# Four q/k buffers with the rotated sum in place, two remainder buffers, and an unpadded router weight in an attention, MoE and FFN kernel

## The chip, the cores and the metric

The kernel runs on one core of one Trainium2 chip, in one launch. The metric is the device time of one execution in microseconds (us), weights and inputs read from HBM and the output written back to it.

## The reference, cut to what matters

The input x has 4 batches of 1024 rows of 256 float32 values. Each row is normalised (`xn`), and two branches run on `xn`: a transformer block with a mixture of experts, and a gated FFN whose output gates it.

```
xn  = layernorm(x)
h   = rmsnorm(xn) * attn_norm_w
q, k, v = h @ w_q, h @ w_k, h @ w_v          # 16 query heads, 4 key/value heads, 16 wide
q, k = rope(q), rope(k)
y   = xn + softmax(causal(q k^T / 4)) v @ w_o
hm  = rmsnorm(y) * moe_norm_w
top 2 of softmax(hm @ gate_w) over 8 experts, their weights made to sum to 1
s   = y + sum over the two of weight * (silu(hm w1_e) * (hm w3_e)) w2_e
g   = silu(((silu(xn gw^T * gs) * (xn uw^T * us)) dw^T) * ds)     # 704 wide, ternary gw, uw, dw
out = x + s * g
```

The rotation takes pairs (a, b) of a head's 16 values to (a cos - b sin, a sin + b cos).

## The kernel before, in words

Each engine has its own instruction list, and semaphores tie the lists together (`wait_ge` on one engine, `then_inc` on another). An engine works its list strictly in order, so an instruction that waits holds all that stands behind it. SyncE (SP) issues all DMAs, also in order.

**Setup.** Weights go through five staging slots (`stage_w`). SP loads them in the order of the list `staged`: wqkv, fgate, fup, fdown, wo, wgate, wg1, wu3, wd2. From each, ScalarE makes a rounded high half (`high`, L753) and VectorE the low remainder (`low`, L946 and L948); a slot is loaded again once the low half from it is done. The router weight `wgate` is 256 x 8. It is held padded to 256 x 128: GpSimd zeroes its slot (L658) behind all its other setup work, SP waits for that (L531) before it issues the load of wgate, and wg1, wu3 and wd2 stand behind it in SP's list. Among the `low` steps VectorE also finds out whether the FFN weights have any low part (L973, L977); SP copies that row (`low_row`, L508), VectorE reduces it to a flag (L980) after `low` of wg1, and TensorE loads the flag and takes one of two branches. Here the low parts are zero, and the shorter branch runs.

**A batch.** Four times the same body: first 12 FFN steps j (two chunks of 512 rows, six blocks of 128 of the 768 padded FFN columns), with the making of q and k threaded through steps 0 to 5; then attention; then 16 expert steps (two chunks, eight experts). Late in the FFN steps the first score blocks for the softmax maxima start (`early_steps`, from j = 6).

**The making of q and k.** The 1024 rows are 8 tiles of 128. For tile i:

- TensorE `project(i)`: q, k and v into one PSUM bank. Waits for the taking of tile i - 1.
- ScalarE `take_qkv(i)` (L780, L781): q and k, scaled, to `qk`, v to `vt`.
- GpSimd `rope(i)` (L677): `ra` = qk times cos, two instructions. VectorE `rope(i)` for tiles i and i + 1 together: eight products with sin into `rb` (L1013), then two sums `rb` = ra + rb (L1019).
- TensorE `turn_parts(i)` (L1313): three transposes of the sum into a second PSUM bank. Waits for the sum and for `part_rest(i - 1)`.
- The split of each value into three bf16 parts in `qkT`: ScalarE `part_hi(i)` (L787) rounds the bank; VectorE `part_rest(i)` (L1026) puts the remainder into `rr`; ScalarE `part_mid(i)` (L793) rounds that; VectorE `part_low(i)` (L1032) stores what is left.

When tiles 0 to 3 have their low part, SP issues 18 copies (L575, L577) that stack the bf16 parts of chunk 0 into `ks` and `qs`; the first 12 of them are what the first score products wait for. Tiles 4 to 7 follow with 18 more.

`qk`, `ra` and `rr` have two, two and one buffer, `rb` four. So `take_qkv(i)` waits for both rotations of tile i - 2, and `part_rest(i)` for `part_low(i - 1)`. The lists of one FFN step j, for 1 <= j <= 3, are:

```
TensorE: gate(j) turn_parts(2j-2) project(2j+2) up(j) turn_parts(2j-1) project(2j+3) down(j-1)
ScalarE: part_hi(2j-2) take_qkv(2j+2) part_mid(2j-2) silu(j) part_hi(2j-1) take_qkv(2j+3) hd_hi(j) part_mid(2j-1)
VectorE: part_low(2j-3) part_rest(2j-2) rope(2j, 2j+1) product(j) part_low(2j-2) part_rest(2j-1)
GpSimd:  rope(2j+2) rope(2j+3) hd_lo(j)
```

There, silu(j) is L821, product(j) is L1097, hd_hi(j) is L830 and hd_lo(j) is L713. Projections end at tile 7, so step 3 has none, and part_low(2j-3) starts at j = 2.

**The router product.** For each batch and chunk, `lg` (L1277) multiplies `wgate` as the stationary operand, 128 columns of which 120 are zero, with 512 columns of `hmT`: six matmuls in fp32r, in halves. ScalarE takes the first 8 rows of the result (L852).

Of the kernel before, what the change touches and what calls it, by code (L numbers as in the profile page):

```python
# [7 lines left out]
P = 128  # L8
F32 = mybir.dt.float32
F32R = mybir.dt.float32r  # L10
BF16 = mybir.dt.bfloat16
ALU = mybir.AluOpType
# [11 lines left out]
TILES = L // P  # L24
# [153 lines left out]
def build(nc, x, w_q, w_k, w_v, w_o, attn_w, moe_w, gate_w, w1, w3, w2,  # L178
# [20 lines left out]
    with ctx:  # L199
# [17 lines left out]
        wd2 = pair("wd2", [P, NE, D])  # L217
        wgate = pair("wgate", [P, KD, P])
        fgate = pair("fgate", [P, KD, FIP])
# [45 lines left out]
        def shared(*stages):  # L265

            made, sizes = [], []
            for stage in stages:
# [25 lines left out]
            [("ao", [P, TILES, D], F32), ("ot", [P, 2, CH], F32)],  # L294
            [("qk", [P, 2, QK], F32), ("ra", [P, 2, QK], F32), ("rb", [P, 4, QK], F32),
             ("rr", [P, 3, P], F32)])
        low_row = sgf[0:1, 0, 0:P]
# [108 lines left out]
            ("wo", wo, KD * D, None),  # L406
            ("wgate", wgate, KD * P, "norm_m"),
            ("wg1", wg1, KD * NE * INTER, "norm_m"),
# [67 lines left out]
        def _(sp):  # L476
# [26 lines left out]
            for n, (name, _, cols, _) in enumerate(staged):  # L503
# [16 lines left out]
                elif name in ("fgate", "fup"):  # L520
                    v = s.rearrange("p (k n) -> p k n", k=KD)
                    w = fg_w if name == "fgate" else fu_w
                    sp.dma_start(v[:, :, 0:FI], w.rearrange("(k p) n -> p k n", p=P)).then_inc(i, 16)
                elif name == "fdown":
                    v = s.rearrange("p (m n) -> p m n", m=FM)
                    sp.dma_start(v[:, 0:FM - 1, :], fd_w[0:(FM - 1) * P, :].rearrange("(m p) n -> p m n", p=P)).then_inc(i, 16)
                    sp.dma_start(v[0:FI - (FM - 1) * P, FM - 1, :], fd_w[(FM - 1) * P:FI, :]).then_inc(i, 16)
                elif name == "wo":
                    sp.dma_start(s.rearrange("p (k n) -> p k n", k=KD), w_o.rearrange("(k p) n -> p k n", p=P)).then_inc(i, 16)
                elif name == "wgate":  # L530
                    sp.wait_ge(consts, 4)  # L531
                    sp.dma_start(s.rearrange("p (k n) -> p k n", k=KD)[:, :, 0:NE],
                                 gate_w.rearrange("(k p) n -> p k n", p=P)).then_inc(i, 16)
                elif name in ("wg1", "wu3"):
                    w = w1 if name == "wg1" else w3
                    v = s.rearrange("p (k e n) -> p k e n", k=KD, e=NE)
                    for k in range(KD):
                        sp.dma_start(v[:, k, :, :], w[:, k * P:(k + 1) * P, :].rearrange("e p n -> p e n")).then_inc(i, 16)
                else:
                    sp.dma_start(s.rearrange("p (e n) -> p e n", e=NE), w2.rearrange("e p n -> p e n")).then_inc(i, 16)  # L540
# [62 lines left out]
        def _(pool):  # L603
# [52 lines left out]

            pool.wait_ge(w_lo_done, SLOT_OF["wgate"] + 1)
            nc.gpsimd.memset(stage_w[:, SLOT_OF["wgate"], 0:KD * P], 0.0).then_inc(consts, 1)  # L658
            pool.wait_ge(w_lo_done, len(staged))
            pool.wait_ge(small_in, 16 * 7)  # L660

            def body(b):
# [8 lines left out]
                def rope(i):  # L671
# [3 lines left out]
                    cos = cos_t[:, i, :].rearrange("p (a r h) -> p a r h", a=1, h=1)  # L675
                    for o, s in zip(blocks(ra[:, i % 2, :]), blocks(qk[:, i % 2, :])):
                        last = nc.gpsimd.tensor_tensor(o, s, cos.to_broadcast(list(o.shape)), ALU.mult)  # L677
# [62 lines left out]
        def _(act):  # L740
# [31 lines left out]
            def body(b):  # L772
                def take_qkv(i):
                    act.wait_ge(qkv_ps.sem, qkv_ps.at(b, i + 1))
                    if i >= 2:
                        act.wait_ge(ra_done.sem, ra_done.at(b, i - 1))
                        act.wait_ge(rb_done.sem, rb_done.at(b, i - 1))
                    if i == 0:
                        act.wait_ge(ratt_done.sem, ratt_done.at(b, 0))
                    nc.scalar.activation(qk[:, i % 2, :], ps_spare[:, 0, 0:QK], ACT.Copy, scale=ratt[:, i:i + 1])  # L780
                    nc.scalar.activation(vt[:, i, :, 0:HD],  # L781
# [9 lines left out]
                def part_mid(i):  # L791
                    act.wait_ge(pr_done.sem, pr_done.at(b, i + 1))
                    nc.scalar.activation(qkT[:, 3:6, i * P:(i + 1) * P], rr[:, :, :], ACT.Copy)\  # L793
                        .then_inc(pmid_done.sem, 1)
# [109 lines left out]
        def _(dve):  # L904
# [76 lines left out]
            dve.wait_ge(small_in, 16 * 7)  # L981
            dve.wait_ge(consts, 4)

            def body(b):
# [15 lines left out]
                def rope(i):  # L1000

                    pair = ((i, 0), (i + 1, 1))
                    if i >= 4:
                        dve.wait_ge(parts_ps.sem, parts_ps.at(b, i - 2))
                    for n, s in pair:

                        sn = sin_t[:, n, :].rearrange("p (a e two h) -> p a e two h", a=1, two=2, h=1)
                        dve.wait_ge(qkv_out.sem, qkv_out.at(b, n + 1))
                        for dst, src in zip(blocks(rb[:, n % 4, :]), blocks(qk[:, s, :])):
                            dst, src = (v.rearrange("p a (e two) h -> p a e two h", two=2) for v in (dst, src))  # L1010
# [5 lines left out]
                    for n, s in pair:  # L1016
                        dve.wait_ge(ra_done.sem, ra_done.at(b, n + 1))
                        dve.wait_ge(rb_done.sem, rb_done.at(b, n + 1))
                        nc.vector.tensor_tensor(rb[:, n % 4, :], ra[:, s, :], rb[:, n % 4, :], ALU.add)\  # L1019
                            .then_inc(rope_done.sem, 1)  # L1020

                def part_rest(i):
                    dve.wait_ge(phi_done.sem, phi_done.at(b, i + 1))
                    if i:
                        dve.wait_ge(parts_out.sem, parts_out.at(b, i))
                    nc.vector.tensor_tensor(rr[:, :, :], ps_spare[:, 1, 0:3 * P].rearrange("p (a t) -> p a t", a=3),  # L1026
                                            qkT[:, 0:3, i * P:(i + 1) * P], ALU.subtract).then_inc(pr_done.sem, 1)

                def part_low(i):
                    dve.wait_ge(pmid_done.sem, pmid_done.at(b, i + 1))  # L1030
                    t = slice(i * P, (i + 1) * P)
                    nc.vector.tensor_tensor(qkT[:, 6:9, t], rr[:, :, :], qkT[:, 3:6, t], ALU.subtract)\  # L1032
                        .then_inc(parts_out.sem, 1)
# [50 lines left out]

                for j in range(CHUNKS * FM):
                    if 2 <= j <= TILES // 2 + 1:
                        part_low(2 * j - 3)
                    if 1 <= j <= TILES // 2:
                        part_rest(2 * j - 2)
                    if 2 * j < TILES:  # L1090
# [179 lines left out]
        def _(pe):  # L1270
# [27 lines left out]
            def body(b, whole):  # L1298
# [9 lines left out]
                def turn_parts(i):  # L1308
# [3 lines left out]
                    for n, at in enumerate((0, P, QK - P)):  # L1312
                        last = nc.tensor.transpose(ps_spare[:, 1, n * P:(n + 1) * P], rb[:, i % 4, at:at + P],  # L1313
                                                   ident[:, :])
# [50 lines left out]
                def pe_side(steps):  # L1365
                    for kind, *at in steps:
# [36 lines left out]
                        elif kind == "lg":  # L1403
                            c, = at
                            pe.wait_ge(hmlo_done.sem, hmlo_done.at(b, (c + 1) * KD))
                            three(side("lg", c), wgate, hmT, lambda a, k: a[:, k, :],
                                  lambda a, k: a[:, k, c * CH:(c + 1) * CH], range(KD)).then_inc(lg_ps.sem, 1)
# [247 lines left out]
```

## Time and profile before

| | |
|---|---|
| median of 3 runs | 1211.27 us (1210.34 to 1211.84) |
| profiled execution | 1210.49 us; its span 1208.6 us |
| mean granted TensorE clock | 0.993 |
| busy, TensorE / VectorE / ScalarE / GpSimd | 89% / 71% / 48% / 28% of the span |
| batches (first projection) | at 44.0, 338.9, 626.6 and 913.6 us |

The span runs from the first to the last instruction of the profiled execution. Its own time is 1.9 us longer than its span. A batch takes about 288 us, of which the first 37 us are the steps with the making of q and k.

### The profile page before, as it was taken

Reading aid. Unit: us, or ns where it says so; the run is one execution under the profiler, and the core shown is the slowest. Engines: PE = TensorE matmul, PEld = TensorE weight load, DVE = VectorE, ACT = ScalarE, POOL = GpSimd, SP = SyncE. Lnnn points to the kernel's source line nnn. Section 1 sums busy time; section 2 is a strip of 40 time slices with the busy share of each in tenths; the row PEclk is TensorE's granted clock in tenths of the full one; section 3 lists DMA queues with packets and bytes.
Section 4 is the critical chain, followed back from the end, with each engine's and each line's share of the span. In section 5 each row is a group of like instructions: output and inputs, shape, how many; then the busy total and the mean of one; then the engine's idle time right before and its main releaser. Section 6 shows DMA issues by size and latency. Waiting matters only on the chain.

```text
span 1208.6 us, 18882 instructions
## 1 busy us (share of the span) xinstructions
PE 1074.2 (89%) x6848; PEld 651.5 (54%) x6880; DVE 854.8 (71%) x1908; ACT 582.0 (48%) x905; POOL 342.0 (28%) x569
## 2 busy tenths in 40 slices
PE   1488999999998999899998999989999899999997
PEld 1455334358875434337886543435887543433786
DVE  7678887655677888845666888864566788884565
ACT  3451664653344456573426266565334445657342
POOL 6233311122542231122434231112254223112242
PEclk9999999999999999999999999999999999999999
DMA  5465000000119100000024700000011910000002
GB/s 140 116 74 59 2 2 1 19 18 1 53 53 117 17 2 1 2 19 18 18 84 57 80 2 2 1 19 13 6 53 53 112 22 2 1 1 19 19 18 70
DMA packets 49918, 41.31 MB, mean 34 GB/s; under 512 B 9824, under 2 KB 49312, under 8 KB 49824
## 3 DMA queue, kind: packets, MB, share of 16 engines
q1 hardware_dynamic: 49824, 40.08, 18.5%
q8 instruction: 56, 0.92, 0.3%
q14 instruction: 38, 0.31, 0.1%
HBM read 19.74 MB, written 4.19 MB: 20 GB/s over the span
## 4 chain that ended last, share of the span: by engine, by line
PE 64%; DVE 19%; ACT 5%; issue 4%; DMA 3%; SPq 3%; POOL 2%; DVEq 0%; ACTq 0%; POOLq 0%
PE ps_main L1277 18%; PE ps_acc L1277 11%; PE ps_spare L1339 10%; PE ps_acc L1537 10%; PE ps_main L1511 7%; DVE mxa L1042 6%; PE ps_spare L1277 2%; ACT pexp L878 2%; DMA qs<-qkT 2%; DVE sgf L1097 2%; DVE mxb L1042 2%; PE ps_spare L1343 2%; PE ps_spare L1361 1%; SPq L575 1%; DVE qkT L1032 1%
## 5 line engine op out<-in xcount | busy, mean ns | idle before, releaser
L878 ACT ACTIVATE pexp<-ps_main 128x1024 f32<-128x1024 f32 (+3 forms) x384 | 293.0, 809 | 191.3 <-PE ps_main L1511 189.0
L1042 DVE TENSOR_REDUCE mxa<-ps_spare 128x1 f32<-128x512 f32 (+3 forms) x432 | 271.7, 665 | 59.4 <-PE ps_spare L1343 32.0
L1339 PE MATMUL ps_spare<-ks,qs 96*128 96x512 bf16 (+3 forms) x768 | 226.7, 334 | 44.9 <-DVE mxa L1042 32.9
L723 POOL TENSOR_SCALAR_AFFINE_SELECT pexp<-pexp 128x256 f32<-128x256 f32 x256 | 103.3, 409 | 422.9 <-ACT pexp L878 420.5
L1339 PEld LDWEIGHTS ps_spare<-ks,qs 96*128 96x128 bf16 x768 | 73.4, 97 | 224.5 <-DVE mxa L1042 118.1
L1511 PE MATMUL ps_main<-qs,ks 99*128 99x512 bf16 (+3 forms) x768 | 175.8, 327 | 4.2 <-ACT pexp L878 4.0
L1537 PE MATMUL ps_acc<-pexp,vt 128*32 128x512 f32 (+3 forms) x1536 | 164.4, 500 | 0.7 <-POOL pexp L723 0.7
L731 POOL TENSOR_TENSOR gu_lo<-sgm,gu_hi 128x512 fp32r<-128x512 f32 x64 | 83.1, 1298 | 205.1 <-ACT gu_hi L897 205.1
L1042 DVE TENSOR_REDUCE mxb<-ps_spare 128x1 f32<-128x384 f32 (+3 forms) x176 | 109.3, 639 | 29.5 <-PE ps_spare L1343 26.8
L897 ACT ACTIVATE gu_hi<-sgm 128x512 fp32r<-128x512 f32 x64 | 40.4, 632 | 166.0 <-DVE sgm L1258 166.0
L1511 PEld LDWEIGHTS ps_main<-qs,ks 99*128 99x128 bf16 x768 | 63.8, 98 | 68.1 <-ACT pexp L878 33.2
L713 POOL TENSOR_TENSOR hd_lo<-sgf,hd_hi 128x512 fp32r<-128x512 f32 x48 | 61.3, 1277 | 137.5 <-ACT hd_hi L830 137.5
L1343 PE MATMUL ps_spare<-causal,identb 128*128 128x128 bf16 x512 | 100.0, 222 | 0.0
L1277 PE MATMUL ps_acc<-wd_hi,gu_hi 128*128 128x256 f32 x256 | 81.8, 319 | 0.0
L1277 PE MATMUL ps_acc<-wd_hi,gu_lo 128*128 128x256 f32 x256 | 71.6, 280 | 0.0
L1277 PE MATMUL ps_acc<-wd_lo,gu_hi 128*128 128x256 f32 x256 | 71.6, 280 | 0.0
L1254 DVE TENSOR_TENSOR sgm<-ps_main,sgm 128x512 f32<-128x512 f32 x64 | 43.9, 686 | 25.8 <-PE ps_main L1277 17.2
L1537 PEld LDWEIGHTS ps_acc<-pexp,vt 128*32 128x32 f32 x1536 | 31.6, 108 | 49.1 <-issue 36.1
L830 ACT ACTIVATE hd_hi<-sgf 128x512 fp32r<-128x512 f32 x48 | 30.3, 631 | 57.7 <-DVE sgf L1097 57.7
L1277 PE MATMUL ps_spare<-wqkv_hi,xnT_hi 128*128 128x384 f32 x64 | 25.5, 398 | 32.9 <-issue 22.1
L1343 PEld LDWEIGHTS ps_spare<-causal,identb 128*128 128x128 bf16 x512 | 50.9, 99 | 6.0
L1277 PE MATMUL ps_main<-hmT_hi,wg_hi 128*128 128x512 f32 x128 | 53.9, 421 | 0.0
(218 smaller groups left out, 2084.2 us busy)
## 6 DMA issues: line engine op xcount, KB each, us to landing
xr<-in_L_attn_x_dram SPq DMA_DIRECT2D x100, 128.0 KB, 2.1
qs<-qkT SPq DMA_DIRECT2D x96, 128.0 KB, 7.8
out_dram<-x SPq DMA_DIRECT2D x16, 256.0 KB, 2.3
ks<-qkT SPq DMA_DIRECT2D x48, 64.0 KB, 6.7
stage_w<-in_L_attn_w_dram SPq DMA_DIRECT2D x4, 512.0 KB, 6.3
stage_w<-in_L_attn_w_dram SPq DMA_DIRECT2D x1, 1024.0 KB, 6.4
stage_w<-in_L_ffn_gate_w_dram SPq DMA_DIRECT2D x1, 704.0 KB, 5.9
stage_w<-in_L_ffn_up_w_dram SPq DMA_DIRECT2D x1, 704.0 KB, 7.3
```

The lines of the kernel that those rows point to most:

```text
L713: nc.gpsimd.tensor_tensor(hd_lo[:, j % 2, :], sgf[:, j % 2, :], hd_hi[:, j % 2, :].bitcast(F32), ALU.subtract).then_inc(flo_done.sem, 1)
L723: nc.gpsimd.affine_select(out=v, in_=v, compare_op=ALU.is_ge, fill=0.0, base=0, pattern=[[0, 2], [1, P]], channel_multiplier=-1)\
L731: nc.gpsimd.tensor_tensor(gu_lo[:, n % 3, :], sgm[:, n % 2, :], gu_hi[:, n % 3, :].bitcast(F32), ALU.subtract).then_inc(mlo_done.sem, 1)
L878: nc.scalar.activation(pexp[:, n % 4, :, 0:w], ps_main[:, 2 * pr:2 * pr + 2, 0:w], ACT.Exp, scale=SCALE).then_inc(exp_done.sem, 1)
L897: nc.scalar.activation(gu_hi[:, n % 3, :], sgm[:, n % 2, :], ACT.Copy).then_inc(mhi_done.sem, 1)
L1042: last = nc.vector.reduce_max(dst, ps_spare[:, bank_of(s), 0:nj * kn].rearrange("p (j n) -> p j n", j=nj), AX_X)
L1254: nc.vector.tensor_tensor(sgm[:, s, :], ps_main[:, 2 + s, :], sgm[:, s, :], ALU.mult)\
L1277: ins = nc.tensor.matmul(out_ap, a_sel(a[x], k), b_sel(bb[y], k), start=first and n == 0, stop=last and n == len(todo) - 1, skip_group_che ...
L1339: ins = nc.tensor.matmul(o, qs[0:SROWS, c, g * GH + j, (qt - c * CT) * P:(qt - c * CT + 1) * P], ks[0:SROWS, g, k0:k0 + kn], start=True, s ...
L1343: ins = nc.tensor.matmul(o[:, kn - P:kn], identb[:, :], causal[:, :], start=False, stop=True, skip_group_check=True)
L1511: ins = nc.tensor.matmul(ps_main[:, 2 * pr + j, 0:w], ks[0:SROWS + MROWS, g, kt * P:(kt + 1) * P], qs[0:SROWS + MROWS, c, g * GH + 2 * pr ...
L1537: ins = nc.tensor.matmul(ps_acc[j * VW:(j + 1) * VW, h % 2, q0:CH], vt[:, kt, g, :], pexp[:, (2 * n + j // 2) % 4, j % 2, 0:CH - q0], star ...
```

## The change

`qk` gets four buffers and the rotated sum goes back into `qk`; `rb` has two. `take_qkv(i)` waits for the transposes of tile i - 4 in place of both rotations of tile i - 2. VectorE's rope waits for its own earlier sums in place of transposes. `rr` gets two buffers, so `part_rest(i)` waits for `part_low(i - 2)`, and `part_rest(2j-2)` now stands ahead of `part_low(2j-3)` on VectorE. The router weight is held as 256 x 8: no zeroing on GpSimd, no wait for it on SP, narrower halves, and products with 8 stationary columns.

```diff
-        wgate = pair("wgate", [P, KD, P])
+        wgate = pair("wgate", [P, KD, NE])
...
-            [("qk", [P, 2, QK], F32), ("ra", [P, 2, QK], F32), ("rb", [P, 4, QK], F32),
-             ("rr", [P, 3, P], F32)])
+            [("qk", [P, 4, QK], F32), ("ra", [P, 2, QK], F32), ("rb", [P, 2, QK], F32),
+             ("rr", [P, 2, 3, P], F32)])
...
-            ("wgate", wgate, KD * P, "norm_m"),
+            ("wgate", wgate, KD * NE, "norm_m"),
...
-                    sp.wait_ge(consts, 4)
-                    sp.dma_start(s.rearrange("p (k n) -> p k n", k=KD)[:, :, 0:NE],
+                    sp.dma_start(s.rearrange("p (k n) -> p k n", k=KD),
...
-            pool.wait_ge(w_lo_done, SLOT_OF["wgate"] + 1)
-            nc.gpsimd.memset(stage_w[:, SLOT_OF["wgate"], 0:KD * P], 0.0).then_inc(consts, 1)
...
-                    if i >= 2:
-                        act.wait_ge(ra_done.sem, ra_done.at(b, i - 1))
-                        act.wait_ge(rb_done.sem, rb_done.at(b, i - 1))
+                    if i >= 4:
+                        act.wait_ge(parts_ps.sem, parts_ps.at(b, i - 3))
...
-                    nc.scalar.activation(qk[:, i % 2, :], ps_spare[:, 0, 0:QK], ACT.Copy, scale=ratt[:, i:i + 1])
+                    nc.scalar.activation(qk[:, i % 4, :], ps_spare[:, 0, 0:QK], ACT.Copy, scale=ratt[:, i:i + 1])
...
-                    if i >= 4:
-                        dve.wait_ge(parts_ps.sem, parts_ps.at(b, i - 2))
+                    if i:
+                        dve.wait_ge(rope_done.sem, rope_done.at(b, i))
...
-                        nc.vector.tensor_tensor(rb[:, n % 4, :], ra[:, s, :], rb[:, n % 4, :], ALU.add)\
+                        nc.vector.tensor_tensor(qk[:, n % 4, :], ra[:, s, :], rb[:, s, :], ALU.add)\
...
-                    if i:
-                        dve.wait_ge(parts_out.sem, parts_out.at(b, i))
+                    if i >= 2:
+                        dve.wait_ge(parts_out.sem, parts_out.at(b, i - 1))
...
+                    if 1 <= j <= TILES // 2:
+                        part_rest(2 * j - 2)
                     if 2 <= j <= TILES // 2 + 1:
                         part_low(2 * j - 3)
-                    if 1 <= j <= TILES // 2:
-                        part_rest(2 * j - 2)
...
-                            three(side("lg", c), wgate, hmT, lambda a, k: a[:, k, :],
+                            three(side("lg", c)[0:NE, :], wgate, hmT, lambda a, k: a[:, k, :],
```

The other lines follow from these: `part_mid`, `part_low` and the transposes read the new buffers, and VectorE waits for three constants in place of four.

## Rows read from the trace of the kernel before

**Rows 1.** The page: busy us of each engine, share of the span, instructions.
```profile
PE 1074.2 (89%) x6848; PEld 651.5 (54%) x6880; DVE 854.8 (71%) x1908; ACT 582.0 (48%) x905; POOL 342.0 (28%) x569
```

**Rows 2.** The chain of waits, third batch: start, us, what.
```profile
642.48 1.21 DVE qkT L1032
...
645.69 0.52 ACT qkT L793
...
649.36 1.21 DVE qkT L1032
...
650.66 0.62 SPq L575
...
658.01 5.63 DMA qs<-qkT
```

**Rows 3.** Timeline of TensorE, first score products, third and fourth batch.
```profile
663.69 0.23 PE L1339 MATMUL ps_spare<-ks,qs 96*128 96x128 bf16 x1 [0.50 <-DMA qs<-qkT]
...
951.61 0.23 PE L1339 MATMUL ps_spare<-ks,qs 96*128 96x128 bf16 x1 [1.43 <-DMA qs<-qkT]
```

**Rows 4.** Timeline, third batch: ScalarE, VectorE, then one TensorE and one ScalarE row.
```profile
632.44 0.53 ACT L780 ACTIVATE qk<-ps_spare,ratt 128x320 f32<-128x320 f32 x1 [1.71 <-DVE rb L1013]
...
636.36 0.56 DVE L1026 TENSOR_TENSOR rr<-ps_spare,qkT 128x384 f32<-128x384 f32 x1 [1.74 <-ACT qkT L787]
636.83 1.84 DVE L1013 TENSOR_TENSOR rb<-qk,sin_t 128x128 f32<-128x128 f32 x8
...
650.67 0.56 DVE L1026 TENSOR_TENSOR rr<-ps_spare,qkT 128x384 f32<-128x384 f32 x1
651.14 1.30 DVE L1013 TENSOR_TENSOR rb<-qk,sin_t 128x128 f32<-128x128 f32 x8
...
653.16 0.75 DVE L1097 SCALAR_TENSOR_TENSOR sgf<-ps_main,scale_u,sgf 128x512 f32<-128x512 f32 x1
653.82 0.55 DVE L1032 TENSOR_TENSOR qkT<-rr,qkT 128x384 bf16<-128x384 f32 x1
654.48 0.56 DVE L1026 TENSOR_TENSOR rr<-ps_spare,qkT 128x384 f32<-128x384 f32 x1
...
655.18 0.52 PE L1313 MATMUL ps_spare<-ident,rb 128*128 128x128 f32 x3 [1.43 <-DVE rr L1026]
...
655.74 0.49 ACT L787 ACTIVATE qkT<-ps_spare 128x384 bf16<-128x384 f32 x1
```

**Rows 5.** Timeline of GpSimd, then the tile view of rr (ns min/median/max).
```profile
646.11 1.01 POOL L677 TENSOR_TENSOR ra<-qk,cos_t 128x256 f32<-128x256 f32 x2 [2.83 <-DVE rb L1019]
...
648.86 1.28 POOL L713 TENSOR_TENSOR hd_lo<-sgf,hd_hi 128x512 fp32r<-128x512 f32 x1
...
L1032 DVE TENSOR_TENSOR qkT<-rr,qkT x32: 547/634/1206, 60.9 to 947.7; 128x384 bf16<-128x384 f32 x32
```

**Rows 6.** Setup: SP's waits, tile view of low_max, timeline of VectorE, TensorE, ScalarE.
```profile
SPq L531 <- POOL stage_w L658: 7.9, 1, 7.9
...
L508 SPq DMA_DIRECT2D sgf<-low_max x1: 552/552/552, 33.6 to 33.6; - x1
...
DMA to landing us min/median/max: 4.3/4.3/4.3
...
36.15 2.48 DVE L948 SCALAR_TENSOR_TENSOR wg_lo<-stage_w,norm_m,wg_hi 128x1024 fp32r<-128x1024 f32 x2 [1.43 <-ACT wg_hi L753]
...
38.55 0.27 DVE L980 TENSOR_REDUCE flag<-sgf 1x1 f32<-1x128 f32 x1
...
43.99 0.69 PE L1277 MATMUL ps_spare<-wqkv_hi,xnT_hi 128*128 128x384 f32 x1 [22.12 <-issue]
...
46.31 0.53 ACT L780 ACTIVATE qk<-ps_spare,ratt 128x320 f32<-128x320 f32 x1 [2.22 <-PE ps_spare L1277]
```

**Rows 7.** Groups by form, TensorE: count, busy us, mean ns.
```profile
L1537 PE MATMUL ps_acc<-pexp,vt 128*32 128x512 f32 x768 | 102.3, 605 | 0.0
...
L1277 PE MATMUL ps_acc<-hmT_hi,wgate_hi 128*128 128x512 f32 x8 | 3.6, 448 | 0.0
L1277 PE MATMUL ps_spare<-hmT_hi,wgate_lo 128*128 128x512 f32 x8 | 3.2, 399 | 0.0
```

More of the change, by code:

```diff
@@ L675, in rope @@
                     cos = cos_t[:, i, :].rearrange("p (a r h) -> p a r h", a=1, h=1)
-                    for o, s in zip(blocks(ra[:, i % 2, :]), blocks(qk[:, i % 2, :])):
+                    for o, s in zip(blocks(ra[:, i % 2, :]), blocks(qk[:, i % 4, :])):
                         last = nc.gpsimd.tensor_tensor(o, s, cos.to_broadcast(list(o.shape)), ALU.mult)
@@ L792, in part_mid @@
                     act.wait_ge(pr_done.sem, pr_done.at(b, i + 1))
-                    nc.scalar.activation(qkT[:, 3:6, i * P:(i + 1) * P], rr[:, :, :], ACT.Copy)\
+                    nc.scalar.activation(qkT[:, 3:6, i * P:(i + 1) * P], rr[:, i % 2, :, :], ACT.Copy)\
                         .then_inc(pmid_done.sem, 1)
@@ L981, in _ @@
             dve.wait_ge(small_in, 16 * 7)
-            dve.wait_ge(consts, 4)
+            dve.wait_ge(consts, 3)
             def body(b):
@@ L1008, in rope @@
                         dve.wait_ge(qkv_out.sem, qkv_out.at(b, n + 1))
-                        for dst, src in zip(blocks(rb[:, n % 4, :]), blocks(qk[:, s, :])):
+                        for dst, src in zip(blocks(rb[:, s, :]), blocks(qk[:, n % 4, :])):
                             dst, src = (v.rearrange("p a (e two) h -> p a e two h", two=2) for v in (dst, src))
@@ L1023, in part_rest @@
                     dve.wait_ge(phi_done.sem, phi_done.at(b, i + 1))
-                    if i:
-                        dve.wait_ge(parts_out.sem, parts_out.at(b, i))
-                    nc.vector.tensor_tensor(rr[:, :, :], ps_spare[:, 1, 0:3 * P].rearrange("p (a t) -> p a t", a=3),
+                    if i >= 2:
+                        dve.wait_ge(parts_out.sem, parts_out.at(b, i - 1))
+                    nc.vector.tensor_tensor(rr[:, i % 2, :, :], ps_spare[:, 1, 0:3 * P].rearrange("p (a t) -> p a t", a=3),
                                             qkT[:, 0:3, i * P:(i + 1) * P], ALU.subtract).then_inc(pr_done.sem, 1)
@@ L1031, in part_low @@
                     t = slice(i * P, (i + 1) * P)
-                    nc.vector.tensor_tensor(qkT[:, 6:9, t], rr[:, :, :], qkT[:, 3:6, t], ALU.subtract)\
+                    nc.vector.tensor_tensor(qkT[:, 6:9, t], rr[:, i % 2, :, :], qkT[:, 3:6, t], ALU.subtract)\
                         .then_inc(parts_out.sem, 1)
@@ L1312, in turn_parts @@
                     for n, at in enumerate((0, P, QK - P)):
-                        last = nc.tensor.transpose(ps_spare[:, 1, n * P:(n + 1) * P], rb[:, i % 4, at:at + P],
+                        last = nc.tensor.transpose(ps_spare[:, 1, n * P:(n + 1) * P], qk[:, i % 4, at:at + P],
                                                    ident[:, :])
```

## The prediction

> **What bounds the kernel now.** I read the page first: TensorE is busy 89% of the span [rows 1], so most stages are its own, and what a change elsewhere can win lies where TensorE stands. The waits by engine then put two such places beside the code that changes: the setup, where TensorE sits 22.12 us before its first projection [rows 6], and the first FFN steps of each batch. The chain of waits shows what sets the end of those steps. It doesn't run through TensorE: in step 2 it goes from one `part_low` on VectorE to ScalarE and back to the next odd `part_low`, from 642.48 to 649.36, a period of 6.88 us [rows 2]. At 650.66, as `part_low(3)` has ended (649.36 + 1.20), SP begins the stacking copies of chunk 0; the twelfth is issued at 658.01 and has landed 5.63 us later [rows 2]. The timeline of TensorE says the same from the other side: its first score product of a batch comes after 0.50 us of waiting for that copy in the third batch and 1.43 in the fourth [rows 3] (0.56 in the other two). So the thing to follow is one number per batch: when `part_low(3)` ends. TensorE scores 13.1 us later (663.69 - 650.56), and whatever the FFN steps win beyond that is given back waiting for the copies.
>
> **Setup.** SP stands 7.9 us for the zeroing of the router's slot, with the loads of wg1, wu3 and wd2 behind it [rows 6]. Without it, wgate's load goes right behind wo's; wg1 and wu3 then wait only for the low halves of the slots they reuse, up to 6 us before they are issued now. What this is worth is read from the chain to TensorE: its flag is reduced at 38.55 and the first projection starts 5.44 us later, at 43.99 [rows 6]. The reduce stands on VectorE behind `wg_lo`, which waited 1.43 us for wg1's high half [rows 6]; that wait goes, and the narrower `wgate_lo` can only add to it. From below: the flag also needs SP's copy of the row, issued at 33.6 and landed 4.3 us later, 37.9 [rows 6], which would leave 0.6 us; that copy now shares the queues with wg1 and wu3, which will be gone, so I expect it sooner. From above: ScalarE idled 2.22 us before the first `take_qkv` [rows 6], so it covers up to that. I take 1.5 us, once, between 0.6 and 2.2, and zero if TensorE's start hangs on something else.
>
> **q and k on ScalarE.** `take_qkv(2j+2)` no longer waits for VectorE's rotation. What it waits for instead, the transposes of tile 2j - 2, stands ahead of `project(2j+2)` in TensorE's list and ahead of it, by `part_hi`, in ScalarE's own, so the new wait is never the last. In step 0 of batches 2 to 4 that brings `take_qkv(2)` from 632.44 [rows 4] to the end of its projection, 632.10 by the timeline: 0.30 us, which reaches `part_rest(0)` through the projection of tile 3 and ScalarE's queue. In the first batch VectorE isn't late there, and nothing is won. From step 1 on silu and product come early, and the part of the chain that ran through ScalarE is gone.
>
> **What paces the steps then.** VectorE's list plus one trip to TensorE and ScalarE. I lay out one step from starts in [rows 4]: `part_rest` to rope 0.47 (650.67 to 651.14); `part_low(2j-3)` 0.66 (as 653.82 to 654.48); rope to product 2.02 (651.14 to 653.16); product to `part_low` 0.66; `part_low` to `part_rest` 0.66; and from that `part_rest` to the next one 1.79, through the remainder (654.48), the transposes (655.18) and `part_hi` (655.74 + 0.49, and a hop of 0.04). Sum 6.26 us against 6.88. The swap of `part_rest` and `part_low` by itself does little: `part_low` used to fill part of the trip, and now VectorE idles through it and does `part_low` after, but without the 0.65 us for which it stood against GpSimd (1.20 against 0.55).
>
> From `part_rest(0)` to the end of `part_low(3)`, before: 650.56 - 636.36 = 14.20 us. After: the first step has no odd `part_low` (6.26 - 0.66) but its rope still meets `hd_lo` (1.84 against 1.30 [rows 4], 0.54): 6.14. The second 6.26. Then `part_rest(4)` to rope's place 0.47 and `part_low(3)` 0.55. Sum 13.42, and 0.1 for each of two even `part_low` that meet the tail of `ra`, 13.6. That is 0.6 us, 0.8 without these; I take 0.7. With the 0.30 of step 0: 1.0 us in each of three batches, 0.7 in the first, 3.7 in all.
>
> **The shared port.** `part_low` takes 547 ns at best and 1206 at worst [rows 5]; the long ones are those that start while GpSimd runs `hd_lo` (648.86 to 650.14 [rows 5], `part_low(3)` at 649.36), and they end 0.4 us after it. `part_rest` and product, which read PSUM, don't stretch. After the change GpSimd's rotations come earlier, since their input does, and nothing in the program keeps them away from `part_low`. In one step GpSimd has two rotations (1.01 [rows 5] and 0.89) and `hd_lo` (1.28), 3.2 us; VectorE has rope and sums (2.0) and two `part_low` (1.1), 3.1. That is 6.3 us of work of both kinds in a step of 6.26. The Trainium skill has the rule that speaks against the change here (SBUF — State Buffer, Who interferes with whom): a VectorE instruction with two SBUF inputs and a GpSimd instruction that reads SBUF exclude each other, and the second waits out the first in full. The trace agrees (1206 against 547 ns). By that rule the step has no slack left, and the sum holds only if the two lists mesh; it is the third case below.
>
> **The router.** Six matmuls in each of eight `lg`: 399 ns each with 128 columns [rows 7], paced 0.23 us apart. With 8 columns the moving side, 512, is the same. No row has a narrow stationary in fp32r. From below, the smaller weights are loaded beside the matmul before, so a gain of at most the first one's extra (448 against 399): 0.05 us x 8 = 0.4. From above, the 32-column f32 products of the same length take 605 ns [rows 7]: 206 ns x 48 = 9.9 us. That row is plain f32 in four column groups at once, so I stay with nothing, and keep both ends. The Trainium skill says that a change of tiling mode drains TensorE (TensorEngine Tiling (Array Packing), Key Properties); if 8 columns count as such a mode, each `lg` would pay for it at entry and exit. By an estimate from the 448 against 399 ns that is 0.05 us a change, under 1 us in all; no row here shows more. The change's other parts (sums into `qk`, two `rb`) are the same instructions on the same sizes, and VectorE's new wait is for its own sums of a step ago.
>
> **The sum.** 1210.49 - 1.5 - 3.7 = 1205.3 us against the profiled execution. The median shown is 0.8 above that execution; I split the difference and say 1205.6 us.
>
> **The rivals.** Second case: the copies don't hold TensorE, because they land sooner once begun earlier. FFN steps 4 and 5 win more than `part_low(3)`: `part_rest(6)`, at 656.44, would come 6.26 after `part_rest(4)`, about 1.8 us earlier than now. Then 4 x 1.8 + 1.5 = 8.7: 1202 us. Against it: in all four batches the copy was last already [rows 3]. Third: the port. If each of the two even `part_low` waits out one whole rotation (0.7 us) the batches lose 1.4 where they won 1.0 or 0.7: 1.9 us lost in all against 1.5 won in setup, about 1211, no change. Against it: where both wait, the trace has them take turns, so a miss costs one instruction and not the row of them. Fourth: the change doesn't do in setup what it says, because TensorE's start is held by the branch or the last loads and not by the flag: 3.7 only, 1207. Fifth, slower: the narrow product goes at the pace of the 32-column row, +9.9 us on a TensorE that has no idle time around `lg`: 1215.5; it decides from 0.11 us a matmul on (5.2 / 48).
>
> **How the numbers follow.** First case 0.52, by itself 1203.5 to 1208; second 0.13; third 0.17; fourth 0.12; fifth 0.06. The range reaches from the second case to the third, 1201.5 to 1211.5, and leaves out the fifth and some of the edges. A change under 0.2% (2.4 us) can't be told from none here. Faster by more than that takes the first two, nearly all of the fourth and little of the third, less something for what I haven't seen: 0.70; same 0.20; slower 0.10.
>
> **What would show it.** Setup: wgate's load issued near 19.3, the flag near 37.0, the first projection near 42.5. Steps: no wait of `qk` (L780) for L1013; `part_rest(2)` to `part_rest(4)` 6.2 to 6.4 us apart where it is 6.88; `part_low(3)` under 0.7 us; first score 13 to 14 us behind it, and TensorE's wait for the copy longer, 1.2 to 2 us. Router: matmuls still 0.23 apart. The prediction is wrong if `part_low` or rope stretch against `ra`, if the copies land sooner than 13 us, or if `lg` grows.

## The result and the profile after

The changed kernel takes 1199.7 us, the median of 4 runs (1198.38 to 1202.94); the kernel before, on the same chip, 1210.8 us. The ratio is 0.9913, with a 95% interval of 0.9889 to 0.9936: 0.9% faster. The medians differ by 11.1 us and the ratio makes it 10.5 (7.7 to 13.4), where the prediction had 5.2 against its profiled execution and 5.7 against the median it was given. The time lies below the range of 1201.5 to 1211.5. The direction and the mechanism were forecast, the size was not.

The profiled execution took 1198.38 us, with a span of 1196.7 us: 11.9 us less span than before. On the page all engines together do much the same work:

```profile
PE 1068.8 (89%) x6848; PEld 645.8 (54%) x6880; DVE 845.0 (71%) x1908; ACT 582.9 (49%) x905; POOL 342.5 (29%) x568
```

TensorE has 5.4 busy us less than in [rows 1], and VectorE 9.8; the other 6.5 of the 11.9 us are time in which TensorE stood. Where it stood is read in the order of the prediction. First the tile view of `rr` and the timeline of VectorE in the third batch, which begins at 617.70 (its first projection); columns are start, us, engine, line, operation, out<-in and the idle time before it.

```profile
L1028 DVE TENSOR_TENSOR qkT<-rr,qkT x32: 547/550/921, 57.1 to 933.9; 128x384 bf16<-128x384 f32 x32
```

```profile
627.16 0.56 DVE L1022 TENSOR_TENSOR rr<-ps_spare,qkT 128x384 f32<-128x384 f32 x1 [1.65 <-ACT qkT L783]
...
633.15 0.56 DVE L1022 TENSOR_TENSOR rr<-ps_spare,qkT 128x384 f32<-128x384 f32 x1 [1.23 <-ACT qkT L783]
633.63 0.55 DVE L1028 TENSOR_TENSOR qkT<-rr,qkT 128x384 bf16<-128x384 f32 x1
634.09 1.30 DVE L1009 TENSOR_TENSOR rb<-qk,sin_t 128x128 f32<-128x128 f32 x8
...
636.11 0.75 DVE L1093 SCALAR_TENSOR_TENSOR sgf<-ps_main,scale_u,sgf 128x512 f32<-128x512 f32 x1
636.77 0.58 DVE L1028 TENSOR_TENSOR qkT<-rr,qkT 128x384 bf16<-128x384 f32 x1
637.28 0.55 DVE L1022 TENSOR_TENSOR rr<-ps_spare,qkT 128x384 f32<-128x384 f32 x1
639.05 0.56 DVE L1022 TENSOR_TENSOR rr<-ps_spare,qkT 128x384 f32<-128x384 f32 x1 [1.23 <-ACT qkT L783]
639.53 0.55 DVE L1028 TENSOR_TENSOR qkT<-rr,qkT 128x384 bf16<-128x384 f32 x1
```

`part_rest(0)` comes 9.46 us behind the batch's first projection (before: 636.36 - 626.61 = 9.75). From `part_rest(2)` (633.15) to `part_rest(4)` (639.05) it is 5.90 us, and `part_low(3)` ends at 640.08, 12.92 us behind `part_rest(0)`, where it was 14.20. The longest `part_low` in the tile view is 921 ns (tile 7 of each batch), and those of tiles 0 to 3 take 0.55 to 0.59 us: `part_low(3)`, which stood against `hd_lo` in [rows 5], now starts after it.

What `take_qkv` waited for shows in the waits of ScalarE (us in total, times, longest us). Before there were two rows for it; of these the second is gone:

```profile
ACT qk L780 <- PE ps_spare L1277: 27.2, 13, 4.2
ACT qk L780 <- DVE rb L1013: 20.5, 11, 2.0
```

```profile
ACT qk L776 <- PE ps_spare L1273: 36.9, 32, 4.2
```

Now the other end of the trip, the chain of waits of the changed kernel in the third batch (start, us, what), and TensorE's first score products of the third and fourth batch:

```profile
639.53 0.56 DVE qkT L1028
...
640.17 0.62 SPq L574
...
647.54 5.52 DMA qs<-qkT
...
653.10 0.23 PE ps_spare L1335
```

```profile
653.10 0.23 PE L1335 MATMUL ps_spare<-ks,qs 96*128 96x128 bf16 x1 [0.78 <-DMA qs<-qkT]
...
938.89 0.23 PE L1335 MATMUL ps_spare<-ks,qs 96*128 96x128 bf16 x1 [2.28 <-DMA qs<-qkT]
```

The trip from `part_low(3)` to the first score is 13.02 us here and 13.0 to 13.9 over the four batches; before it was 13.1 to 14.1. TensorE's wait for the copies has grown, from 0.56, 0.56, 0.50 and 1.43 us to 1.89, 1.40, 0.78 and 2.28: 3.3 us of what the FFN steps won is given back there.

The setup, timeline of VectorE, TensorE and ScalarE:

```profile
32.36 2.47 DVE L944 SCALAR_TENSOR_TENSOR wg_lo<-stage_w,norm_m,wg_hi 128x1024 fp32r<-128x1024 f32 x2
34.76 0.27 DVE L976 TENSOR_REDUCE flag<-sgf 1x1 f32<-1x128 f32 x1
...
41.28 0.69 PE L1273 MATMUL ps_spare<-wqkv_hi,xnT_hi 128*128 128x384 f32 x1 [21.86 <-issue]
...
43.61 0.53 ACT L776 ACTIVATE qk<-ps_spare,ratt 128x320 f32<-128x320 f32 x1 [2.18 <-PE ps_spare L1273]
```

The flag is reduced 3.79 us earlier than in [rows 6], but TensorE starts only 2.71 us earlier. And the router's products, by form:

```profile
L1273 PE MATMUL ps_acc<-hmT_hi,wgate_hi 128*8 128x512 f32 x8 | 3.2, 395 | 0.0
L1273 PE MATMUL ps_spare<-hmT_hi,wgate_lo 128*8 128x512 f32 x8 | 3.2, 396 | 0.0
```

Counted along the program, the 11.9 us of span are 2.71 us up to the first projection; 7.42 us between a batch's first projection and its first score (1.49, 2.48, 1.68 and 1.77 in the four batches); and 1.79 us in the rest. The last is mostly one thing that isn't the change's. In the first batch of the kernel before, the windows view shows the granted clock (the column after POOL) at 0.96 in two stretches of 40 us:

```profile
84.00:124.00 40.00, 34.30 (x202) 21.08 (x203) 32.65 (x59) 11.24 (x18) 11.43 (x8) 0.96 0.64 64
...
204.00:244.00 40.00, 35.86 (x245) 13.64 (x244) 24.52 (x57) 24.35 (x33) 7.28 (x18) 0.96 0.05 15
```

In the changed kernel the same stretches of the program, 3 us earlier, have 1.00, and this batch is 2.33 us shorter behind its first score. For a short part of such a stretch the clock is at its lower level (1.2 GHz). Of the twelve profiles of this document eight have both stretches at 0.96 or less, five of them of kernels with the change, so their absence here is luck. The time from a batch's first score to the next batch's first projection (or the end), summed over the batches, is 1010.7 to 1014.2 us in the four kernels with the old rope and 1008.7 to 1013.4 in the eight with the new one: the 1.79 us are scatter.

### The profile page after: what moved, and what is told of

Same layout as the page of the kernel before. It is cut to its first block, busy times and chain, and to the rows that moved or that the text cites. A ratio compares the mean times of both kernels' runs of the same rounds, so it can differ in the third digit from the quotient of the medians.

```text
span 1196.7 us, 18872 instructions
## 1 busy us (share of the span) xinstructions
PE 1068.8 (89%) x6848; PEld 645.8 (54%) x6880; DVE 845.0 (71%) x1908; ACT 582.9 (49%) x905; POOL 342.5 (29%) x568
## 4 chain that ended last, share of the span: by engine, by line
PE 66%; DVE 20%; ACT 4%; issue 4%; SPq 3%; DMA 2%; POOL 1%; DVEq 0%; ACTq 0%
PE ps_main L1273 19%; PE ps_acc L1273 11%; PE ps_spare L1335 10%; PE ps_acc L1533 9%; PE ps_main L1507 7%; DVE mxa L1038 6%; PE ps_spare L1273 3%; ACT pexp L874 2%; DVE sgf L1093 2%; DMA qs<-qkT 2%; PE ps_spare L1339 2%; DVE mxb L1038 2%; PE ps_spare L1357 1%; SPq L574 1%; SPq L576 1%
## 5 line engine op out<-in xcount | busy, mean ns | idle before, releaser
L1273 PE MATMUL ps_main<-hmT_hi,wu_hi 128*128 128x512 f32 x128 | 53.1, 415 | 0.0
```

The costliest lines, as they stand in the source:

```text
L1273: ins = nc.tensor.matmul(out_ap, a_sel(a[x], k), b_sel(bb[y], k), start=first and n == 0, stop=last and n == len(todo) - 1, skip_group_che ...
```

## The experiments

The theory after the result: `take_qkv`'s wait for the rotation paced the steps; without it `part_low(3)` ends 1.6 us earlier in each batch, the first score follows at an unchanged distance, and setup adds 1 to 3 us once. The rivals: the order of `part_rest` and `part_low` did it, or the setup did most of it. In the traces, "`part_low(3)`" and "first score" are counted from the batch's first projection; before they stood at 23.95 and 37.08 us in the third batch, after at 22.38 and 35.40.

**The router's part alone.** The kernel before with the narrow weight, and without the zeroing and SP's wait:

```diff
-        wgate = pair("wgate", [P, KD, P])
+        wgate = pair("wgate", [P, KD, NE])
...
-                    sp.wait_ge(consts, 4)
...
-            pool.wait_ge(w_lo_done, SLOT_OF["wgate"] + 1)
-            nc.gpsimd.memset(stage_w[:, SLOT_OF["wgate"], 0:KD * P], 0.0).then_inc(consts, 1)
```

> The kernel before with the router weight unpadded and nothing else changed. In the kernel after, TensorE's first projection came 2.71 us sooner (41.28 for 43.99), 3.3 us behind the landing of wd2's load in both kernels. Theory: setup alone gives this part, and the batches are as before: first projection near 41.3 to 42.4 (some of the 2.71 came from VectorE's normalising, which met less of GpSimd's memsets, and may not repeat), part_low(3) 23.95 us into a batch, time 1.5 to 3 us under before. Rival: the narrow products in the batches give part of the gain: then more than 3 us, with lg's matmuls shorter by more than the 0.05 us each seen on the first one.

1207.9 us against 1210.39; ratio 0.9976 (0.9967 to 0.9986). The batches stand as before (23.98 and 37.07 in the third). By the ratio it is worth 2.9 us (1.7 to 4.0), by the medians 2.5. The first projection missed what I expected: it comes at 43.37, only 0.62 us earlier than in the kernel before. This profile is of the slowest of the 12 runs (1209.31 us), and its span is 1.0 us shorter, so it can't show where the rest of the gain lies.

**The wait put back.** The changed kernel with the zeroing and SP's wait as before:

```diff
+                    sp.wait_ge(consts, 4)
...
+            pool.wait_ge(w_lo_done, SLOT_OF["wgate"] + 1)
+            nc.gpsimd.memset(stage_w[:, SLOT_OF["wgate"], 0:KD * P], 0.0).then_inc(consts, 1)
```

> The kernel after, with the zeroing of the router's slot on GpSimd and SP's wait for it put back; the weight stays narrow. Theory: the first projection goes back to about 44, and the batches keep what they won: part_low(3) 22.4 us into a batch, first score 35.4, time 6 to 9 us under before. Rival: most of the gain was setup and a lucky clock: then under 4 us.

1202.03 us; ratio 0.9933 (0.9913 to 0.9953). `part_low(3)` at 22.34 and first scores at 35.29 to 36.40 in batches 2 to 4, as in the changed kernel. By the ratio, the rope's part and the narrow product hold 8.1 us (5.7 to 10.5) of the 10.5. With the router's 2.9 that makes 11.0, the narrow product counted twice: the two parts add up within the intervals.

**The order alone.** The kernel before with two remainder buffers and `part_rest` ahead of `part_low`; the weight is narrow, for room, and the wait of setup kept:

```diff
-             ("rr", [P, 3, P], F32)])
+             ("rr", [P, 2, 3, P], F32)])
...
-                    if 2 <= j <= TILES // 2 + 1:
-                        part_low(2 * j - 3)
                     if 1 <= j <= TILES // 2:
                         part_rest(2 * j - 2)
+                    if 2 <= j <= TILES // 2 + 1:
+                        part_low(2 * j - 3)
```

> The kernel before with two remainder buffers and part_rest ahead of part_low on VectorE, and qk, ra and rb as before; the router weight is narrow to make room, with the zeroing and SP's wait kept, so setup stays. Theory (the wait of take_qkv for the rotation was what paced the steps): the step stays 6.9 us, because rope starts no sooner, and part_low(3), now behind part_rest(4), ends about 0.4 us later in each batch: time 0 to 2 us above before. Rival (the order is what won): step under 6.5 us and 3 us or more faster.

1211.54 us; ratio 0.9999 (0.9981 to 1.0018). `part_low(3)` ends at 24.05, only 0.1 us later than before. The step is 6.59 us (639.18 to 645.77), where I expected it to stay at 6.9 and the rival had it under 6.5; the time is the theory's. The timelines of VectorE and ScalarE say why the step isn't shorter: the port is no longer met (0.55), but the product still waits for silu, which ScalarE does behind the waiting `take_qkv`.

```profile
639.18 0.56 DVE L1026 TENSOR_TENSOR rr<-ps_spare,qkT 128x384 f32<-128x384 f32 x1 [1.32 <-ACT qkT L787]
...
642.76 0.75 DVE L1097 SCALAR_TENSOR_TENSOR sgf<-ps_main,scale_u,sgf 128x512 f32<-128x512 f32 x1 [0.53 <-ACT sgf L821]
643.42 0.55 DVE L1032 TENSOR_TENSOR qkT<-rr,qkT 128x384 bf16<-128x384 f32 x1
643.89 0.55 DVE L1026 TENSOR_TENSOR rr<-ps_spare,qkT 128x384 f32<-128x384 f32 x1
645.77 0.56 DVE L1026 TENSOR_TENSOR rr<-ps_spare,qkT 128x384 f32<-128x384 f32 x1 [1.33 <-ACT qkT L787]
646.25 0.55 DVE L1032 TENSOR_TENSOR qkT<-rr,qkT 128x384 bf16<-128x384 f32 x1
```

```profile
640.93 0.53 ACT L780 ACTIVATE qk<-ps_spare,ratt 128x320 f32<-128x320 f32 x1 [1.78 <-DVE rb L1013]
...
641.96 0.69 ACT L821 ACTIVATE sgf<-ps_main,scale_g 128x512 f32<-128x512 f32 x1
```

**The old order in the changed kernel.** Only the swap undone:

```diff
-                    if 1 <= j <= TILES // 2:
-                        part_rest(2 * j - 2)
                     if 2 <= j <= TILES // 2 + 1:
                         part_low(2 * j - 3)
+                    if 1 <= j <= TILES // 2:
+                        part_rest(2 * j - 2)
```

> The kernel after with part_low(2j-3) put back ahead of part_rest(2j-2); all else as after. Theory (VectorE's list plus the trip through TensorE and ScalarE paces the steps): part_low then fills the trip of about 1.8 us in which VectorE idles, part_low(3) no longer waits for part_rest(4) and ends 0.8 to 1.5 us sooner in a batch than the 22.4 of after, even where it meets hd_lo; as the first score hangs on the copies behind it, time 3 to 5 us under after, 14 to 16 under before. Rival (the new order is part of the gain): part_low(3) meets hd_lo as before (1.2 us), the step goes back towards 6.9 us, time 2 us or more above after.

1199.2 us; ratio 0.9902 (0.9886 to 0.9919), which can't be told from the changed kernel's 0.9913. My expectation fell: `part_low(3)` at 22.20 is 0.2 us earlier, not 0.8 to 1.5. The rival's fell as well: `part_low(3)` meets `hd_lo`, but the step is 6.06 us and the time is not above the changed kernel's. GpSimd and VectorE show what took the rest:

```profile
640.98 1.28 POOL L710 TENSOR_TENSOR hd_lo<-sgf,hd_hi 128x512 fp32r<-128x512 f32 x1
```

```profile
641.33 1.35 DVE L1028 TENSOR_TENSOR qkT<-rr,qkT 128x384 bf16<-128x384 f32 x1 [0.59 <-ACT qkT L789]
```

`part_low(3)` starts 0.35 us into `hd_lo` and ends 0.42 behind its end: it stands against it once more and takes 1.35 us for 0.55. By the Trainium skill (SBUF — State Buffer, Who interferes with whom) the second of the two waits out the first in full. This trace agrees but for 0.13 us: behind the end of `hd_lo` come 0.42 us, and alone it takes 0.55. The order in the change trades this stall for idle time on VectorE (1.23 us ahead of `part_rest(4)`), at equal price.

**The buffers alone.** The kernel before with four `qk`, the sum in place and two `rb`; one `rr`, the old order, the padded router:

```diff
-                    if i >= 2:
-                        act.wait_ge(ra_done.sem, ra_done.at(b, i - 1))
-                        act.wait_ge(rb_done.sem, rb_done.at(b, i - 1))
+                    if i >= 4:
+                        act.wait_ge(parts_ps.sem, parts_ps.at(b, i - 3))
...
-                        nc.vector.tensor_tensor(rb[:, n % 4, :], ra[:, s, :], rb[:, n % 4, :], ALU.add)\
+                        nc.vector.tensor_tensor(qk[:, n % 4, :], ra[:, s, :], rb[:, s, :], ALU.add)\
```

> The kernel before with the four q and k buffers, the sum in place and two buffers for the sine products alone; one remainder buffer, the old order on VectorE, the padded router. Theory (it is the wait of take_qkv for the rotation that paced the steps, and nothing else of the change): the batches as in e2_keepwait, part_low(3) ends 22.2 to 22.7 us behind a batch's first projection, first score at 35.2 to 35.7, time 1202 to 1204 us. Rival (the second remainder buffer is needed for it, since part_rest(2j+1) waits for part_low(2j) with one buffer): part_low(3) at 23.0 to 23.7, first score near 36.5, 1206 to 1209 us.

1205.01 us; ratio 0.9944 (0.9924 to 0.9964), 6.8 us (4.4 to 9.2). `part_low(3)` at 22.42 and first score at 35.62: the buffers alone give 1.53 of the 1.57 us. The median lies 1 us above what I expected, within the interval. The edit also changes what VectorE's rope waits for (its own earlier sums in place of transposes), but that wait was never the last. In the kernel before rope has one row in the waits of VectorE, and it isn't one for TensorE:

```profile
DVE rb L1013 <- ACT vt L781: 4.0, 2, 2.3
```

The timeline of VectorE, with the buffers alone, shows two more things:

```profile
643.20 0.59 DVE L1031 TENSOR_TENSOR qkT<-rr,qkT 128x384 bf16<-128x384 f32 x1
643.90 0.56 DVE L1025 TENSOR_TENSOR rr<-ps_spare,qkT 128x384 f32<-128x384 f32 x1
645.05 1.15 DVE L1031 TENSOR_TENSOR qkT<-rr,qkT 128x384 bf16<-128x384 f32 x1 [0.59 <-ACT qkT L792]
```

The port is met here too (1.15). And from `part_low` to the next `part_rest` it is 0.70 us with one remainder buffer; in the changed kernel, with two, it is 0.51 (636.77 to 637.28). With one, `part_rest` waits for the `part_low` right ahead of it. This step takes 6.25 us. That this is close to the 6.26 of the prediction is chance: the sum there was for the new order, in which no `part_low` meets `hd_lo`.

**The copies let go by part.** In the changed kernel SP waits for all three parts before it copies any. Here each pair of copies waits for its own part:

```diff
-                    wait_apart(sp, parts_out.sem, parts_out.at(b, (c + 1) * CT))
                     for a in range(2):
                         for t, (qp, kp) in enumerate(TERMS):
+                            if a == 0 and t in (0, 1, 4):
+                                part = (phi_done, pmid_done, parts_out)[max(qp, kp)]
+                                wait_apart(sp, part.sem, part.at(b, (c + 1) * CT))
```

> The kernel after, with SP's first twelve copies of a chunk let go by part: the pair that needs only high parts waits for part_hi(3), the next three pairs for part_mid(3), and only the last two for part_low(3); the same 36 copies in the same order. Theory (the first score hangs on these copies, and the FFN steps have won more than they pass on, shown by TensorE's wait of 0.8 to 2.3 us for them): copies begin about 2.8 us sooner in a batch, TensorE's wait for them goes, first score about 34.0 us into a batch where it is 35.4; time 4 to 7 us under after, 15 to 18 under before. Rival (the copies' end is set by something else than their start, such as the DMA queues' own pace): first score stays near 35.4 and the time that of after.

1194.26 us (1193.02 to 1194.97); ratio 0.9862 (0.9841 to 0.9883). The intervals don't meet the changed kernel's: it beats both. `part_low(3)` stays at 22.38. The first copy goes 4.3 us sooner into the third batch (18.18 for 22.47) where I expected 2.8, the first score comes at 33.81, and it waits for no copy:

```profile
651.53 0.23 PE L1337 MATMUL ps_spare<-ks,qs 96*128 96x128 bf16 x1
```

Over the four batches the first score is 6.8 us earlier than in the changed kernel, against 0.51% (6.2 us) of time. That is the 6.3 us that TensorE waited for the copies there (1.89 + 1.40 + 0.78 + 2.28), but for the scatter of a profile: nothing is left to win at this gate.

**The same edit in the kernel before.**

> The kernel before with SP's copies of q and k let go by part, as in e5_bypart, and nothing of the change. Theory (in the kernel before TensorE came to its first score only 0.5 to 1.4 us ahead of the copies, so that the copies were nearly met by the FFN steps themselves): the wait for the copies goes, and no more: first score 0.5 us sooner in batches 2 and 3, near 36.6 and 1.4 sooner in the fourth; 4 x 0.5 to 1.0 = 2 to 3 us, 1207.5 to 1209. Rival (copies alone held the batch): first score 1.6 us sooner in all batches, near 35.4, 1204 to 1205 us.

1206.86 us; ratio 0.9962 (0.9946 to 0.9979): 4.6 us (2.5 to 6.5). The first score of the third batch, which begins at 622.85, waits for no copy here either:

```profile
659.29 0.23 PE L1341 MATMUL ps_spare<-ks,qs 96*128 96x128 bf16 x1
```

The first score moves from 37.08 to 36.44 in the third batch and from 38.02 to 36.44 in the fourth, the wait and no more, as the theory has it; the four batches win 4.2 us, more than I expected, since 1.25 us of it fell in the first. In the kernel before the copies were nearly met; in the changed one the same edit brings the first scores 6.8 us forward. The times alone (4.6 and 6.2 us) can't tell the two apart, the traces can: at 36.44 the first score is not at the 35.4 of the rival, so the copies alone did not hold the batch.

**Setup, three edits.** The loads of the second batch's x held back until TensorE has begun; with that, wd2's load put ahead of the flag's copy; and both with the copies by part:

```diff
+                if b == 0:
+                    sp.wait_ge(qkv_ps.sem, 1)
                 for n in range(4):
                     load_x(b, n, last)
```

> The kernel after, with the first four loads of x for batch 1 held on SP until the first projection is done; they are needed only in attention. In both traces an instruction packet moves when the last weight load and these loads have drained, and TensorE starts about 2.6 us behind it, though its flag is ready 6.5 us (after) or 5.4 us (before) ahead of the start. Theory: TensorE's code for the branch waits behind those loads; with 0.5 MB less the packet moves up to 1.4 us sooner and the first projection is near 40 to 41; time 0.5 to 1.5 us under after. Rival (a set time from the flag on): first projection 5.4 to 6.5 us behind the flag, no change.

```diff
-                if n == len(staged) - 1:
-                    sp.wait_ge(ffn_low_max, 2)
-                    sp.dma_start(low_row, low_max[:, 3:4]).then_inc(low_max_in, 16)
...
                     sp.dma_start(s.rearrange("p (e n) -> p e n", e=NE), w2.rearrange("e p n -> p e n")).then_inc(i, 16)
+                    sp.wait_ge(ffn_low_max, 2)
+                    sp.dma_start(low_row, low_max[:, 3:4]).then_inc(low_max_in, 16)
```

> As the one before, and wd2's load now stands ahead of the copy of the flag's row on SP, so it is issued near 26.5 in place of 32.2. Theory (code waits behind the loads): the loads have drained before the flag is known, the packet follows the flag at once, and the first projection comes 3.5 to 4.5 us behind the flag, near 39; ScalarE has wd2's high half by 36 and is not in the way; time 1.5 to 3 us under after. Rival (a set time from the flag on): first projection 5.4 to 6.5 us behind the flag, near 41 or later, since the flag's copy now runs beside wd2's load.

> Both of these on the kernel after: copies let go by part, wd2's load ahead of the flag's copy, and the loads of x held. They touch different places, so the gains should add: 6 to 9 us under after, 17 to 20 under before, ratio 0.983 to 0.987. If the two are one and the same (time lost only shifts to the next wait), it is that of the better one alone.

1200.58 us (ratio 0.9918, 0.9897 to 0.9939), 1202.0 us (0.9915, 0.9884 to 0.9946) and 1193.82 us (0.9863, 0.9842 to 0.9885). None differs from its kernel without these edits, so the gains that I expected of them in time don't show, and the two don't add up to more than the copies by part alone. In the traces the way from flag to first projection fell to 4.94, 4.82 and 4.76 us, from 6.06 to 6.52 in the four kernels without the wait and without the edit. With x held alone the first projection comes at 40.01, as expected; with wd2 first it comes at 41.54 and not near 39, since the flag itself was late (36.72).

## Why the prediction missed

*The place and the chain: right.* The number to follow was when `part_low(3)` ends, and the first score kept its 13 us behind it. What the steps won beyond was given back at the copies (3.3 us). Waits of 1.2 to 2 us were forecast; two of the four lie there, the others at 0.78 and 2.28.

*The head start of step 0: right.* 0.30 us forecast, 0.29 measured. In the first batch nothing was forecast, and `part_rest(0)` came 0.51 us earlier; but in the first batch the way from the first projection to `part_rest(0)` scatters between 11.7 and 13.0 us over the twelve profiles, so this isn't shown to be the change's.

*What paces the steps: right in kind, mis-sized; this is the step that failed.* The prediction laid out 6.26 us and measured is 5.90. Four terms held: 0.48, 2.02, 0.66 and 1.77 us. The two that failed are `part_low` to rope, taken as 0.66 and measured 0.46, and `part_low` to `part_rest`, 0.66 and measured 0.51. Both came from one row of [rows 4], 653.82 to 654.48. That row held a wait: with one remainder buffer `part_rest` waits for the `part_low` just ahead of it on its own engine, and no idle time is shown for it. The diff takes that wait away, and rope never had it. The runs show the difference: with four `qk` it is 0.70 us with one remainder buffer and 0.51 with two. With two `qk` it is the same: 0.66 us with one remainder buffer, 0.47 with two (643.42 to 643.89 above). The other thing that `part_rest` waits for, `part_hi` of its tile, was long done in that row of the kernel before (it ends at 652.74, against 654.48):

```profile
652.26 0.48 ACT L787 ACTIVATE qkT<-ps_spare 128x384 bf16<-128x384 f32 x1
```

So the first step came to 5.99 us, not 6.14, and the second to 5.90, not 6.26. Of the 0.2 us set aside for the port only 0.03 for each even `part_low` was needed. `part_rest(0)` to the end of `part_low(3)` came to 12.92 us, not 13.6.

*The sum by its terms.* `part_low(3)` forecast 3.7 us earlier over the four batches, measured 4 x 1.28 + 3 x 0.30 + 0.51 = 6.5; another 0.9 us came from copies that landed sooner than in that profile before, 0.89 of it in the second batch (13.90 to 13.01), which no step of the change explains. With the 2.71 us to the first projection in place of 1.5 and 1.79 in the rest, the 5.2 forecast becomes 11.9. So of the 6.7 us that were missing, the mis-sized steps are 2.3 (4 times 1.28 in place of 0.7), the largest single term; 0.5 is the first batch's start, 1.2 the setup, 0.9 the copies and 1.8 the rest. The last two are scatter of the two profiles: here luck carried the time further from the forecast. The timed runs, which don't hang on one profile, put the batches' part with the narrow product at 8.1 us (5.7 to 10.5) where 3.7 were forecast.

*Setup: the size right for the flag, but not for TensorE's start, and the range too narrow for one profile.* The flag stands at 36.4 to 38.6 us in five profiles with the wait (mean 37.32) and at 34.8 to 36.9 in four without it (35.67): 1.65 us, where 1.5 were forecast. But the first projection goes from 42.80 to 42.05 only, because the way from flag to TensorE grows from 5.47 to 6.38 us. So the fourth rival, that TensorE's start is held by something else, was half right. The timed runs give 2.9 us (1.7 to 4.0) for the router's part; 0.75 there and 0.4 in the products make 1.2, and where the rest is the traces don't show. That stays open.

*The order: right.* "By itself does little": 0.9999 in one kernel, no difference in the other.

*The port rival: fell in this kernel.* The even `part_low` took 0.58 us, although it stands (636.77 to 637.35) inside four rotation instructions of GpSimd:

```profile
635.94 2.17 POOL L674 TENSOR_TENSOR ra<-qk,cos_t 128x256 f32<-128x256 f32 x4 [2.49 <-DVE qk L1015]
```

These take 2.17 us where they took 1.01 + 0.89 in the third batch before. So here most of the price fell on GpSimd, which had time: it had idled 2.49 us ahead of them. The rival isn't empty, though: in the old order `part_low(3)` took 1.35 and 1.15 us.

*The second rival, copies that land sooner: fell* as put, since 13.0 us stayed; that its 1202 us lies nearest to the time is chance. *The fifth, the narrow product: fell.* It takes 391 to 397 ns, against 393 to 448 in [rows 7] and its neighbours; 0.4 us in all, the bound from below.

## What to carry to other kernels

When a step is laid out from starts in a timeline, ask of each gap whether the later instruction waits for the earlier one: a wait on the engine's own last instruction hides in the gap and shows no idle time (0.19 us here: 0.66 against 0.47, 0.70 against 0.51), and a change that adds a buffer takes it away. Where a chain is shortened, look at the gate that it feeds: here twelve copies stood behind one semaphore that only the last four of them needed, and to let them go by part won all that TensorE still waited there. A setup that scatters by 1 to 2 us between profiles is to be judged from several of them, or from timed runs.

## What the runs showed of the hardware

TensorE's start behind the flag follows an instruction packet that travels with the data. The DMA view of one microsecond (queue, packets, MB, share of 16 engines), first of the kernel before, 41 to 42 us, then of the changed one, 38 to 39, and of the one with wd2's load ahead of the flag's copy and x held back, 38 to 39:

```profile
q1 hardware_dynamic: 88, 0.07, 21.4%
q8 instruction: 1, 0.02, 6.2%
```

```profile
q1 hardware_dynamic: 224, 0.20, 60.1%
q8 instruction: 1, 0.02, 6.8%
```

```profile
q8 instruction: 1, 0.02, 7.0%
```

In the first two the packet moves in the microsecond in which the data queue runs dry, and TensorE starts some 2.5 us later (43.99 and 41.28). In the third there is no data on the way, the packet follows the flag (36.72) by about 2 us, and TensorE starts at 41.54, 4.82 us behind the flag, against 5.44 and 6.52. The Trainium skill (Runtime: NRT & Kernel Launch, Instruction fetch mechanics) has it that a taken branch out of the fetched window must fetch its target by DMA before it goes on. The traces fit that, though the profile names the queue of the packet and not its engine: in all twelve TensorE starts 2.4 to 2.8 us behind the packet. They add that loads in flight seem to hold the fetch up. In the two kernels whose loads had landed before the flag (wd2 first, with and without the copies by part) the packet follows the flag by 2.0 and 2.2 us. In the other ten it follows by 2.5 to 4.0 us, and within 0.7 us of the end of the last load. Against 4.82 us that is 0.6 us of the way in the kernel before (5.44) and 1.7 in the changed one (6.52), whose flag comes 3.8 us earlier and whose loads end only 2.6 us earlier. On average the way grew by 0.9 us without the wait, about half of the 1.65 us by which the flag comes earlier. One profile stands apart: in the kernel before with its copies by part the way is 4.93 us with loads in flight, so the delay isn't there in every execution.
